# Row sums of squares for a deferred RMS norm: channel blocks added on VectorE, one-column products on TensorE

**Profile.** How to read it: one execution, slowest core, us unless ns; L and a number is a source line. 1 busy time by engine, 2 the same in 40 slices (tenths; PEclk the granted TensorE clock), 3 DMA queues, 4 the chain that set the end, 5 groups by cost and what they waited for, 6 DMA issues and landing times.

```text
span 515.8 us, 9476 instructions; the slowest of 8 cores (507.6 to 515.8 us)
## 1 busy us (share of the span) xinstructions
PE 468.5 (91%) x2852; PEld 237.3 (46%) x2905; DVE 333.3 (65%) x491; ACT 250.5 (49%) x377; POOL 190.4 (37%) x161
## 2 busy tenths in 40 slices
PE   1478898799999999999999999999999999899996
PEld 1334354354545564444444444444555554444442
DVE  5898889575793367788887877765222332138676
ACT  4755593877477531322566464321455457353300
POOL 0168785036000096336849730340222221044420
PEclk9997999799999999999999999999999999899999
DMA  7999995439974059993936900199954549959994
GB/s 224 329 335 332 199 161 167 139 64 233 274 273 165 1 71 126 178 180 74 207 107 99 173 14 3 37 250 164 334 216 131 149 115 154 323 159 309 324 382 181
DMA packets 33840, 94.89 MB, mean 184 GB/s; under 512 B 4288, under 2 KB 4416, under 8 KB 33664
## 3 DMA queue, kind: packets, MB, share of 16 engines
q1 hardware_dynamic: 20304, 63.09, 35.9%
q0 software_dynamic: 12336, 27.01, 31.7%
q10 hardware_dynamic: 1152, 4.19, 2.6%
HBM read 92.44 MB, written 24.90 MB: 227 GB/s over the span
## 4 chain that ended last, share of the span: by engine, by line
PE 63%; DVE 12%; DMA 9%; issue 8%; ACT 4%; POOL 1%; DVEq 1%; ACTq 1%; SPq 0%; POOLq 0%
PE ps L1060 34%; PE ps L1173 13%; PE ps L1191 10%; PE ps L1055 5%; DMA xst<-xmain 4%; DMA xs<-xnrows,smap 2%; DVE q L644 2%; DMA xst<-xpre 2%; DMA wst<-wo 2%; DVE kg L719 2%; DVE bnr L630 1%; DVE bnr L631 1%; ACT xg L933 1%; DVE tnv L433 1%; DVE kg L708 1%
## 5 line engine op out<-in xcount | busy, mean ns | idle before, releaser
L1060 PE MATMUL ps<-xg,wk 128*128 128x512 bf16 x492 | 122.2, 387 | 5.8 <-ACT xg L933 3.6
L1060 PE MATMUL ps<-xg,wv 128*128 128x512 bf16 x501 | 121.9, 385 | 5.2 <-ACT wv L933 4.6
L1173 PE MATMUL ps<-arena,xsT 128*128 x357 | 83.6, 384 | 3.2 <-ACT xsT L933 2.4
L1060 PEld LDWEIGHTS ps<-xg,wk 128*128 128x128 bf16 x512 | 49.7, 100 | 61.5 <-issue 9.2
L1060 PEld LDWEIGHTS ps<-xg,wv 128*128 128x128 bf16 x512 | 49.4, 99 | 59.2 <-issue 7.2
L851 DVE TENSOR_TENSOR z<-ps,xs 128x1024 f32<-128x1024 f32 x23 | 28.2, 1225 | 67.7 <-PE ps L1173 67.7
L965 ACT ACTIVATE th<-ps,hwr 128x512 f32<-128x512 f32 x32 | 22.0, 688 | 99.5 <-PE ps L1060 99.4
L1060 PE MATMUL ps<-xg,wr 128*128 128x512 bf16 x252 | 60.3, 379 | 0.2
L544 POOL DMA_INDIRECT xs<-xnrows,smap x23 | 22.8, 991 | 95.2 <-DVE z L851 71.6
L1191 PE MATMUL ps<-woT,yall 128*128 128x512 bf16 x249 | 55.8, 379 | 1.5 <-issue 1.0
L1173 PEld LDWEIGHTS ps<-arena,xsT 128*128 128x128 bf16 x368 | 35.8, 99 | 41.8 <-issue 5.0
(11 more groups left out here) (122 smaller groups left out, 625.2 us busy)
## 6 DMA issues: line engine op xcount, KB each, us to landing
arena<-ewt POOLq DMA_DIRECT2D x40, 256.0 KB, 17.5
xst<-xpre SPq DMA_DIRECT2D x16, 512.0 KB, 14.2
xst<-xmain SPq DMA_DIRECT2D x16, 512.0 KB, 13.4
xres<-xmain SPq DMA_DIRECT2D x16, 512.0 KB, 11.6
out<-ot SPq DMA_DIRECT2D x15, 512.0 KB, 9.9
escr<-ewt POOLq DMA_DIRECT2D x24, 256.0 KB, 13.8
hsrows<-hb SPq DMA_DIRECT2D x23, 256.0 KB, 5.3
wst<-wk SPq DMA_DIRECT2D x8, 512.0 KB, 13.4
```

Source lines behind the costliest of these rows:

```text
L1060: inst = tensor.matmul(bank(b), wkvr[m, c][:, kc, :], xg[g][:, kc, :], start=(kc == 0), stop=(kc == NCH - 1))
L1173: inst = tensor.matmul(bank(PAIR[i % 3][nh]), xsT[i % 2][:, kc, :], rows, start=(kc == 0), stop=(kc == NCH - 1))
```

**Starting point.**

- time, median of 3 runs: 517.93 us (517.84 to 518.52)
- the profiled execution: 517.4 us
- its span on the slowest core (core 0): 515.8 us
- spans of the 8 cores: 507.6 to 515.8 us
- mean granted TensorE clock, 8 cores: 0.982 to 0.992
- TensorE matmul busy: 468.5 us (91%)
- VectorE busy: 333.3 us (65%)
- ScalarE busy: 250.5 us (49%)
- GpSimd busy: 190.4 us (37%)
- chain that ended last: TensorE 63%, VectorE 12%, DMA 9%

**Task.**

```python
xn = _layernorm(x)
# recurrent branch
r = sigmoid(bitlinear(xn, Wr)); k = bitlinear(xn, Wk); v = bitlinear(xn, Wv)
state = ...                      # decayed running sum of k*v along T
y = r * state
s = bitlinear(rmsnorm(y, ln_w), Wo)   # rmsnorm: y * rsqrt(mean(y*y over channels) + eps) * w
# expert branch, one of 8 experts a token
g = silu(xn + expert_out[chosen])
out = x + s * g
```

**Modification.** A square tile `sq` holds 8 channel blocks for 128 tokens. Before, TensorE multiplied each of the 8 blocks by a column of ones, 8 products a tile, 32 a batch. Now VectorE reduces the 8 blocks to one 128x128 float32 tile `ssum`, copies it to bf16 (`ssp[..., 0, :]`), and subtracts to get the bf16 remainder (`ssp[..., 1, :]`); TensorE takes two products a tile, 8 a batch. Of these `square_sums`, 0 to 5 follow the VectorE work of expert tiles 17 to 22, 6 to 11 stand between the last expert tile and output tile 0, and 12 to 15 follow output tiles 3, 5, 7 and 9. ScalarE squares tiles 0 to 5 in expert tiles 17 to 22 behind the eviction of the transposes and ahead of the silu, tile 6 behind the last silu, 7 to 11 behind the factors of batch 0, and 12 to 15 behind those of batch 1. The square buffers are two instead of four, released by the reduction. `rms(0)` is issued ahead of the product of expert tile 22, one tile later than before.

```diff
--- before.py
+++ after.py
@@ -125,9 +125,8 @@
     EV += A_T[_u] + A_TV[_u]
 for _n in range(32):
     EV += B_T[_n]
-EV += [("s", i) for i in range(1, 22)]
-EV += [("rms", 0), ("s", 22)]
-EV += [("rms", b) for b in range(1, 4)]
+EV += [("s", i) for i in range(1, NT)]
+EV += [("rms", b) for b in range(4)]
 EVN = {key: e for e, key in enumerate(EV)}
 
 
@@ -283,7 +282,9 @@
         place = at("place", [128, 16, 128], BF16, 68 * KB)
         idcol = at("idcol", [128, 2, 16, 24], BF16, 77 * KB)
 
-        sq = [at(f"sq{i}", [128, NCH, 128], BF16, 2 * i * KB) for i in range(4)]
+        sq = [at(f"sq{i}", [128, NCH, 128], BF16, 2 * i * KB) for i in range(2)]
+
+        ssp = at("ssp", [128, 8, 2, 128], BF16, 4 * KB)
         xres = [at(f"xres{t}", [128, D], F32, (8 + 4 * t) * KB) for t in range(16)]
         hg = [at(f"hg{i}", [128, D], BF16, (72 + 2 * i) * KB) for i in range(8)]
         ot = [at(f"ot{i}", [128, D], F32, (88 + 4 * i) * KB) for i in range(10)]
@@ -347,6 +348,7 @@
         tei = tail("tei", [128, 24], I32)
         rsl = tail("rsl", [128, 16], F32)
         rsv = tail("rsv", [128, 16], F32)
+        ssum = tail("ssum", [128, 128], F32)
         assert BASE + cur[0] <= 229368, cur[0]
 
         ps = stack.enter_context(nc.psum_tensor("ps", [128, 4096], F32))
@@ -395,6 +397,7 @@
         xres_in = [sem(f"xres_in{i}") for i in range(16)]
         hg_in = [sem(f"hg_in{i}") for i in range(8)]
         sq_done, rms_log, rms_out = sem("sq_done"), sem("rms_log"), sem("rms_out")
+        sum_raw, sum_high, sum_done = sem("sum_raw"), sem("sum_high"), sem("sum_done")
         wo_mm, o_mul, o_add = sem("wo_mm"), sem("o_mul"), sem("o_add")
         out_done = [sem(f"out_done{i}") for i in range(10)]
 
@@ -843,12 +846,30 @@
                     slot_map()
                 own_unit(n)
 
+            def square_sums(t):
+                vector.wait_ge(sq_done, t + 1)
+                if t >= 1:
+                    vector.wait_ge(sum_done, t)
+                vector.tensor_reduce(ssum[:], sq[t % 2][:].rearrange("p k t -> p t k"), AX.X,
+                                     ALU.add).then_inc(sum_raw, 1)
+                if t >= 8 and t % 4 == 0:
+                    full(vector, ("rms", t // 4 - 2))
+                vector.wait_ge(sum_raw, t + 1)
+                vector.tensor_copy(ssp[:, t % 8, 0, :], ssum[:]).then_inc(sum_high, 1)
+                vector.wait_ge(sum_high, t + 1)
+                vector.tensor_tensor(ssp[:, t % 8, 1, :], ssum[:], ssp[:, t % 8, 0, :],
+                                     ALU.subtract).then_inc(sum_done, 1)
+
             for i in range(NT):
                 vector.wait_ge(e_mm, 2 * i + 2)
                 vector.wait_ge(xs_in[i % 5], 16 * (i // 5 + 1))
                 if i >= 2:
                     vector.wait_ge(h_done, i - 1)
                 vector.tensor_tensor(z[i % 2][:], pair(i), xs[i % 5][:], ALU.add).then_inc(z_done, 1)
+                if i >= 17:
+                    square_sums(i - 17)
+            for t in range(6, 12):
+                square_sums(t)
             for t in range(16):
                 vector.wait_ge(rms_out, t // 4 + 1)
                 vector.wait_ge(hg_in[t % 8], 16 * (t // 8 + 1))
@@ -864,6 +885,8 @@
                     vector.wait_ge(xres_in[t], 16)
                     vector.tensor_tensor(ot[t % 10][:, lo:hi], ot[t % 10][:, lo:hi], xres[t][:, lo:hi],
                                          ALU.add).then_inc(o_add, 1)
+                if t in (3, 5, 7, 9):
+                    square_sums(12 + (t - 3) // 2)
 
         @block.scalar
         def _(scalar):
@@ -972,9 +995,9 @@
                     scalar.preload_act_table_set("silu_and_others")
 
             def square(t):
-                if t >= 4:
-                    full(scalar, ("rms", t // 4 - 1))
-                scalar.activation(sq[t % 4][:], yall[:, :, t * 128:(t + 1) * 128], AF.Square).then_inc(sq_done, 1)
+                if t >= 2:
+                    scalar.wait_ge(sum_raw, t - 1)
+                scalar.activation(sq[t % 2][:], yall[:, :, t * 128:(t + 1) * 128], AF.Square).then_inc(sq_done, 1)
 
             def late_expert(e):
                 scalar.wait_ge(ex_cast[e - 5], 16 * 8)
@@ -992,15 +1015,13 @@
                     evict(("s", i + 1))
                 if i == 0:
                     late_expert(7)
+                if i >= 17:
+                    square(i - 17)
                 scalar.wait_ge(z_done, i + 1)
                 if i >= 3:
                     scalar.wait_ge(hs_out[i % 3], 16 * (i // 3))
                 scalar.activation(hb[i % 3][:], z[i % 2][:], AF.Silu).then_inc(h_done, 1)
-                if 16 <= i < 20:
-                    scalar.wait_ge(e_mm, 32)
-                    square(i - 16)
-                elif i == 22:
-                    square(4)
+            square(6)
             scalar.preload_act_table_set("natural_log_exp_and_others")
             for b in range(4):
                 key = ("rms", b)
@@ -1010,9 +1031,8 @@
                 freed(scalar, key)
                 scalar.activation(rsv[:, 4 * b:4 * b + 4], rsl[:, 4 * b:4 * b + 4], AF.Exp,
                                   scale=-0.5).then_inc(rms_out, 1)
-                if b < 3:
-                    for t in range(5 if b == 0 else 4 * b + 4, 4 * b + 8):
-                        square(t)
+                for t in range(*((7, 12), (12, 16), (0, 0), (0, 0))[b]):
+                    square(t)
 
         @block.tensor
         def _(tensor):
@@ -1137,17 +1157,17 @@
 
             def rms(b):
                 key = ("rms", b)
-                tensor.wait_ge(sq_done, 4 * b + 4)
+                tensor.wait_ge(sum_done, 4 * b + 4)
                 claim(key)
                 for t in range(4):
-                    for kc in range(NCH):
-                        inst = tensor.matmul(tbank(key)[:, t:t + 1], sq[t][:, kc, :], ones[:, 0:1],
-                                             start=(kc == 0), stop=(kc == NCH - 1))
+                    for j in range(2):
+                        inst = tensor.matmul(tbank(key)[:, t:t + 1], ssp[:, 4 * (b % 2) + t, j, :], ones[:, 0:1],
+                                             start=(j == 0), stop=(j == 1))
                 inst.then_inc(tb_full[EVN[key] % 2], 1)
 
             ereg = tensor.alloc_register("expert_rows")
             for i in range(NT):
-                if i == 21:
+                if i == 22:
                     rms(0)
                 if i + 1 < NT:
                     transposes(("s", i + 1))
```

**Forecast.** TensorE was taken to bound the output stage; VectorE's added sums would delay tile 11 and the end by 8.9 us, with nothing subtracted for removed products, already within that wait. Forecast 526.5 us, range 521.5 to 531.5.

**Outcome.** Slower: a run takes 3.5% more time than it did.

The changed kernel took 537.81 us (median of 10 runs, lowest 532.84) beside 518.33 us for the kernel before (median of 10 runs on the same chips). The ratio is 1.0349, 95% interval 1.0303 to 1.0394, so it is slower by about 18 us.

The account below looks back on a forecast made before the run.

Parts of the forecast that it names:

- TensorE bounds the output stage: Output stage: TensorE's tiles run back to back and VectorE idles between them; an output tile costs VectorE 2.60 us.
- some 6.5 us had been forecast: Output tile 3: seven sums ahead of the first output multiply move its start from 462.86 to near 469.4 us.
- the first five sums hide between expert tiles: Expert tiles: the first five of VectorE's 16 added sums hide between the tiles.
- The price of a sum: VectorE: 2.0 us a sum, from reduction 1.23, copy 0.2, remainder 0.3 and waits 0.25 us.
- the forecast for that distance: Last z to output tile 11: TensorE would start tile 11 at 502.4 us instead of 493.44.
- 1 us for waiting on squares: Ahead of the first output multiply: 1 us of VectorE waiting for squares, beside seven sums of 2.0 us.
- the end only moves along: From output tile 11 on: the end moves with that tile's start, +8.9 us.
- the backlog: Output stage: VectorE's delay stays; batch 3 needs sum 15, behind ten output tiles and four more sums, at 502.1 us.
- the removed products: TensorE: 24 of each 32 one-column products go, 0.7 of 0.94 us a batch; the path gains at most 2.1 us.

**Why the direction was right and the size wrong.**

The main cause of the outcome: between the last z (VectorE's addition in the last expert tile) and the fourth batch of row factors, batch 3, VectorE has to sum eleven square tiles beside ten output tiles of 2.60 us, and one such sum took 2.70 us. With the reduction cut to one block of eight and nothing else touched, the kernel took 519.16 us instead of 537.81. The distance from the last z to output tile 11 went from 40.3 us in the kernel before to 55.9 in the changed one, and to 42.6 with the cheap reduction. Most of the loss is the amount of this work: with all 1024 elements summed, but read in order, the kernel still took 530.44 us. The rest comes from reading them 256 bytes apart, and from the lower clock that the longer wait left behind.

1. That TensorE bounds the output stage and VectorE has too little idle time there for the sums: right. TensorE stood 11.54 us at output tile 3 and 5.38 us ahead of batch 3, both times for VectorE. Counted from the last z, tile 3 started 10.8 us later than before (20.5 instead of 9.7), where some 6.5 us had been forecast.
2. That the first five sums hide between expert tiles: right. One z followed the other every 3.90 us in both kernels, which the sums just fit, and the last z did not come later (451.83 us on the slowest core, 453.12 before, on another core).
3. The price of a sum is the step that failed. It was put at 2.0 us, the reduction at the 1.23 us of an elementwise operation on 1024 elements. The reduction took 1.89 us and the sum 2.70; copy (0.23) and remainder (0.29) were as put. The cause is the access pattern: the reduction takes for each token one element of each of eight blocks, 256 bytes apart. With eight neighbouring elements instead, same tile and same amount, it took 1.21 us, the distance from the last z to tile 11 was 49.5 us, and the forecast for that distance had been 49.3 (453.1 to 502.4). So the sum of the forecast was sound, and the layout carried 6.4 of the 6.6 us by which it missed this distance. The longer sums themselves added more, some 7.5 us over eleven, but 1 us of it was made good: the forecast had put 1 us for waiting on squares, and with the slow sums VectorE never waited for one. The rows showed only contiguous operations of that size; taking their duration for a transposed view was the mistake. The Trainium skill, "SBUF — State Buffer", section "Specifications (TRN2)", says that each access that crosses to a new 16-byte line pays a penalty; this trace agrees, with 0.68 us more for 1024 elements of bf16 read 256 bytes apart, but only these two distances were read, so the runs do not show that the lines are the reason. By "VectorE: DVE Perf Modes" of the Trainium skill, section "The perf-mode tier table (the rule you actually need)", a reduction runs at the plain rate whatever the type; the trace agrees, as the contiguous one in bf16 took 1.21 us and an addition of 1024 elements in float32 1.22.
4. That behind tile 11 the end only moves along: wrong by 2.9 us. Tiles 11 to 15 took 20.31 instead of 17.43 us, since TensorE came out of the 5.38 us wait at a granted clock of 0.50. With contiguous reads that wait was 2.39 us on the slowest core, the clock stayed at 1.00 and the 80 products took 17.43 us. The same fall behind the wait at tile 3 (15.80 instead of 13.97 us for four tiles) cost nothing more, as VectorE was behind anyway.
5. The sum on the slowest cores: forecast 8.9 us, plus 6.6 for the distance to tile 11 (step 3), plus 2.9 for the clock, less 1.3 for the earlier last z, is 17.1; the spans went from 515.8 to 533.1 us, 17.3.
6. That the backlog, once there, stays until batch 3: right. With four of the six sums moved from ahead of output tile 0 to between the output tiles, the time was 536.09 us, although tile 3 started 9.6 us behind the last z instead of 20.5. The amount counts, not the place.
7. That the removed products are worth 2.1 us at most: nothing speaks against it. A batch fell from 0.94 to 0.34 us, so three of them hold 1.8 us. With two products of eight and no sums anywhere, the ratio was 0.9976 (0.9946 to 1.0006), a gain of 1.2 us, and at most 2.8. The other parts of the change alone, the squares ahead of the silu and batch 0 one tile later, gave 1.0017 (0.9973 to 1.0060).

What stays open: how much of the 1.2 us of the two-product kernel is real, since its interval reaches from nothing to 2.8 us; and what in the memory or the engine makes the distant reads dearer. A contiguous layout with the correct sums was tried only through ScalarE's strided writes, which made it slower for another reason (553.45 us).

**What to carry to other kernels.**

Before work moves from one engine to another, count what the receiver must do between two deadlines, not over the whole span: VectorE was 65% busy over the kernel, but of the 40.3 us between the last z and output tile 11 ten output tiles already took 26, and eleven sums asked for another 29. Price a reduction by its reads, and look for a row with the same distance between elements; a transposed view of a blocked tile cost half as much again here. And a wait can cost more than its length where TensorE falls to the lower clock behind it: 2.9 us behind one of 5.4 us here.

**What was not expected of the hardware.**

- A VectorE reduction of 1024 bf16 elements into 128 sums took 1.89 us with elements 256 bytes apart and 1.21 us with neighbours, from the same tile.
- ScalarE's square of 1024 bf16 elements took 1.06 us written in order and 4.79 us written 16 bytes apart, 4.5 times as long. Moving the stride from VectorE's reads to ScalarE's writes made the price of it more than five times larger (3.7 us instead of 0.68).
- TensorE was at a granted clock of 0.50 after 5.38 us of waiting, at 1.00 after 2.39 us. The length of the wait alone does not decide: in the kernel before, one core came out of a wait of 2.66 us at 0.50 and took 16.81 instead of 13.97 us for 64 products, while with the reduction cut to one block another core stood idle for 3.24 us and kept 1.00.
